# Sixteen of 32 token chunks transposed by DMA instead of TensorE, and the statistics of four of them taken by ScalarE

**Trace summary.** One profiled execution on the slowest core, in us unless ns is written; L12 is line 12 of the kernel. 1 busy time (PEld: TensorE's weight loads), 2 busy tenths in 40 slices (PEclk: granted clock), 3 DMA queues, 4 the chain that ended last, 5 costly groups with the idle time before them and its releaser, 6 DMA issues.

```text
span 2474.3 us, 33929 instructions; the slowest of 8 cores (2472.8 to 2474.3 us)
## 1 busy us (share of the span) xinstructions
PE 2445.0 (99%) x12002; PEld 1132.2 (46%) x12002; DVE 1222.1 (49%) x1560; ACT 554.3 (22%) x801; POOL 197.9 (8%) x378
## 2 busy tenths in 40 slices
PE   7999999999999999999999999999999999999999
PEld 4645444444444444444444444444444444444444
DVE  6844867673333354333345677843333353332364
ACT  5751233331111111111110255411111111111100
POOL 0000000000000000000000000100000000000000
PEclk9999999999999999999999999999999999999999
DMA  8921688755545454555559755555455454545484
GB/s 219 217 40 19 117 144 148 126 96 85 93 85 93 78 94 80 91 87 85 94 97 187 133 86 86 85 95 94 78 93 85 85 90 84 94 83 94 77 157 107
DMA packets 72881, 252.47 MB, mean 102 GB/s; under 512 B 8080, under 2 KB 8336, under 8 KB 72464
## 3 DMA queue, kind: packets, MB, share of 16 engines
q0 software_dynamic: 53712, 195.59, 48.0%
q1 hardware_dynamic: 19008, 54.72, 8.9%
HBM read 426.96 MB, written 18.87 MB: 180 GB/s over the span
## 4 chain that ended last, share of the span: by engine, by line
PE 96%; DVE 2%; issue 1%; DMA 1%; ACT 0%; DVEq 0%; POOL 0%; ACTq 0%; POOLq 0%
PE ps L782 69%; PE ps L655 15%; PE ps L555 3%; PE ps L592 3%; PE ps L569 2%; PE ps L764 2%; PE ps L626 1%; DVE blk L1205 1%; DMA blk<-wkt 1%; PE ps L537 1%; PE ps L508 0%; PE ps L608 0%; DVE tb L1361 0%; PE ps L634 0%; PE ps L580 0%
## 5 line engine op out<-in xcount | busy, mean ns | idle before, releaser
L782 PE MATMUL ps<-blk,ring 128*128 128x512 f16 x8064 | 1742.6, 379 | 7.6 <-DVE tu L1351 3.2
L782 PEld LDWEIGHTS ps<-blk,ring 128*128 128x128 f16 x8064 | 788.4, 98 | 961.1 <-issue 11.8
L655 PE MATMUL ps<-blk,ring 128*128 128x512 f16 x1792 | 391.2, 379 | 3.0 <-DVE tu L1255 2.9
L655 PEld LDWEIGHTS ps<-blk,ring 128*128 128x128 f16 x1792 | 174.8, 98 | 216.0 <-issue 6.1
L1410 DVE TENSOR_TENSOR tb<-ps,ta 128x512 f32<-128x512 f32 x72 | 49.8, 691 | 400.2 <-PE ps L782 400.2
L396 POOL DMA_DIRECT2D ring<-h_t x256 | 135.1, 528 | 1402.5 <-PE ps L782 1247.0
L1420 DVE TENSOR_TENSOR ring<-ring 128x2048 f16<-128x2048 f16 x72 | 88.1, 1224 | 178.1 <-PE ps L782 178.1
L1010 ACT ACTIVATE blk<-ps,cst 128x512 f16<-128x512 f32 x64 | 44.0, 688 | 549.9 <-PE ps L782 549.8
L1361 DVE TENSOR_TENSOR tb<-ps,tb 128x512 f32<-128x512 f32 x72 | 49.8, 692 | 187.3 <-PE ps L782 187.1
L1010 ACT ACTIVATE blk<-ta,cst 128x512 f16<-128x512 f32 x64 | 46.2, 721 | 338.1 <-DVE ta L1358 338.1
L1205 DVE TENSOR_TENSOR blk<-blk 128x2048 f16<-128x2048 f16 x96 | 113.4, 1218 | 4.8 <-ACT blk L1010 3.7
(11 more groups left out here) (103 smaller groups left out, 1313.0 us busy)
## 6 DMA issues: line engine op xcount, KB each, us to landing
ring<-h_t POOLq DMA_DIRECT2D x256, 512.0 KB, 6.2
ring<-w_t POOLq DMA_DIRECT2D x96, 512.0 KB, 9.7
blk<-x_tm SPq DMA_DIRECT2D x32, 512.0 KB, 8.2
blk<-x_fm SPq DMA_DIRECT2D x16, 512.0 KB, 9.5
part_fm<-blk SPq DMA_DIRECT2D x16, 512.0 KB, 5.8
blk<-part_fm SPq DMA_DIRECT2D x32, 256.0 KB, 21.0
out_fm<-blk SPq DMA_DIRECT2D x32, 256.0 KB, 7.9
ring<-wqkv_t POOLq DMA_DIRECT2D x8, 512.0 KB, 11.2
```

The source lines that it names most:

```text
L655: m = pe.matmul(out, left, right, start=(k in (1, 2, 5) and c == 0), stop=(c == 3), skip_group_check=k not in (1, 2, 5))
L782: m = pe.matmul(bank(k, G), w[:, kc * 128:(kc + 1) * 128], chunk(OPERAND[layer][k], kc), start=(first and kc == 0), stop=(kc == 15), skip_ ...
```

**Old kernel.**

- time, undisturbed execution: 2477.34 us
- profiled execution: time, span of the slowest core: 2477.05 us, 2474.3 us
- TensorE busy, share of the span: 2445.0 us, 99%
- VectorE, ScalarE busy: 1222.1 us, 554.3 us
- granted TensorE clock, all eight cores: 1.0
- 60 to 80 us: busy TensorE, VectorE, ScalarE: 20.00, 19.23, 16.98 us
- 60 to 80 us: DMA share, GB/s: 1.01, 256
- 120 to 140 us: busy TensorE, VectorE, ScalarE: 20.00, 6.27, 12.85 us

**Computes.**

```python
xn = layernorm(x)                              # x: (4, 4096, 1024) f32
q, k, v = split(xn @ Wqkv + bqkv)
q, k = q / norm(q), k / norm(k)                # over the 1024 features
kv = sum over tokens of k * v                  # over all 4096 tokens
attn = (q * kv) @ Wout + bout
h = silu(xn @ w1.T * s1) * (xn @ w2.T * s2)    # 4096 wide
h = gelu(h @ h1.T * sh1); h = gelu(h @ h2.T * sh2)
out = x + attn + h @ w3.T * s3
```

**Change tried.** Chunks 16 to 31 are no longer transposed by TensorE and copied by ScalarE: SP's queue issues one DMA transpose from the normalised chunk `xt[g]` to `xT[g % 4]`, once the chunk is normalised and the key form of the chunk four before is done. There are four `xT` buffers instead of six. The mean and variance of chunks 18, 22, 26 and 30 are taken by ScalarE, in two passes over the chunk with accumulation and one small operation between, instead of VectorE's `bn_stats` and `bn_aggr`; what the two passes write besides their sums goes to a slot of the weight ring that no weight has used yet, and the load that would use it waits for them.

```diff
-NXT = 6
+NXT = 4
+OWN = 16
+SCALAR = [18, 22, 26, 30]
+VECTOR = [g for g in range(NCH) if g not in SCALAR]
...
+            def turn_chunk(g):
+                sp.wait_ge(s_xt, g + 1)
+                if g >= OWN + NXT:
+                    sp.wait_ge(s_mm["k"], g - NXT + 1)
+                sp.dma_start_transpose(out=xT[g % NXT].rearrange("p (c t) -> p c t", c=DC), in_=xt[g][:, 0:D]
+                                       ).then_inc(s_turn[g % NXT], 16)
+
-            for g in range(NXS, NCH):
+            for g in range(NXS, NCH + NXS):
                 sp.wait_ge(s_xt, g - NXS + 1)
-                load_tokens(g)
+                if g < NCH:
+                    load_tokens(g)
...
+                if g - NXS >= OWN:
+                    turn_chunk(g - NXS)
...
             def key_form(g):
-                pe.wait_ge(s_ev, g + 1)
+                if g < OWN:
+                    pe.wait_ge(s_ev, g + 1)
+                else:
+                    pe.wait_ge(s_turn[g % NXT], 16 * ((g - OWN) // NXT + 1))
...
             for g in range(NCH):
-                if g + 2 < NCH:
+                if g + 2 < OWN:
                     transpose_chunk(g + 2)
                 key_form(g)
...
+            def measure(g):                      # ScalarE
+                n = SCALAR.index(g)
+                part = part_mean[:, n:n + 1]
+                ac.wait_ge(s_x[g % NXS], 16 * (g // NXS + 1))
+                if n:
+                    ac.wait_ge(s_dev, n)
+                ac.activation(read_only, xs[g % NXS], AF.Identity, scale=f32(1.0 / (32 * D)), accum_out=part
+                              ).then_inc(s_sum, 1)
+                ac.wait_ge(s_sum, 2 * n + 1)
+                ac.activation(mv[:, 2 * g:2 * g + 1], part, AF.Identity, scale=f32(32.0)).then_inc(s_sum, 1)
+                ac.activation(read_only, xs[g % NXS], AF.Square, bias=part, scale=f32(-1.0 / 32),
+                              accum_out=mv[:, 2 * g + 1:2 * g + 2]).then_inc(s_dev, 1)
...
-                if g + 2 < NCH:
+                if g + 2 < OWN:
                     take_chunk(g + 2)
+                if g + 7 in SCALAR:
+                    measure(g + 7)
...
             for g in range(NCH):                 # VectorE
-                if g + 6 < NCH:
+                if g + 6 in VECTOR:
                     measure(g + 6)
...
                 square_sum(g)
-                if g + 6 < NCH:
+                if g + 6 in VECTOR:
                     aggregate(g + 6)
```

More of the change, by code:

```diff
@@ L205, in build_program @@
         rsum_h = at(57088, 2)[:, 0:1]
+        part_mean = small[:, 218:218 + len(SCALAR)]
         mrow = {}
@@ L249, in bank @@
             return ps[:, n * 512:(n + 1) * 512]
+        read_only = slot(7).bitcast(F32)
         def sem(name):
@@ L259, in build_program @@
         s_form = sem("s_form")
+        s_turn = [sem(f"s_turn{j}") for j in range(NXT)]
+        s_sum, s_dev = sem("s_sum"), sem("s_dev")
         s_Bk, s_Bv, s_B, s_kb = sem("s_Bk"), sem("s_Bv"), sem("s_B"), sem("s_kb")
@@ L407, in pool_program @@
                     po.wait_ge(s_mm["k"], 26)
+                    po.wait_ge(s_dev, len(SCALAR))
                 if (kind, i, n) == ("w1", 0, 0):
@@ L420, in pool_program, with scalar_before, vector_before @@
                 load((kind, i, n))
+        def scalar_before(g):
+            return len([c for c in SCALAR if c < g])
+        def vector_before(g):
+            return len([c for c in VECTOR if c < g])
         def out_rows(j, q):
@@ L866, in inverse_deviation @@
                 r = rstd[:, 2 * m:2 * m + 2]
-                ac.wait_ge(s_ag, 2 * m + 2)
+                ac.wait_ge(s_ag, vector_before(2 * m + 2))
+                if scalar_before(2 * m + 2) > scalar_before(2 * m):
+                    ac.wait_ge(s_sum, 2 * scalar_before(2 * m + 2))
+                    ac.wait_ge(s_dev, scalar_before(2 * m + 2))
                 ac.activation(r, mv[:, 4 * m + 1:4 * m + 4:2], AF.Ln, bias=f32(EPS)).then_inc(s_vln, 1)
@@ L889, in take_chunk @@
                 src = area(("T", 0, g)).bitcast(F16).rearrange("p (c t) -> p c t", c=DC)
[L890 to L896, removed]
+                ac.activation(own_tile(g), src, AF.Identity).then_inc(s_ev, 1)
             def key_roots():
@@ L1068, in measure @@
                 ve.wait_ge(s_x[g % NXS], 16 * (g // NXS + 1))
-                if g >= 2:
-                    ve.wait_ge(s_ag, g - 1)
+                n = VECTOR.index(g)
+                if n >= 2:
+                    ve.wait_ge(s_ag, n - 1)
                 for h in range(2):
-                    ve.bn_stats(bn[g % 2][:, 6 * h:6 * h + 6], xs[g % NXS][:, h * 512:(h + 1) * 512]).then_inc(s_bn, 1)
+                    ve.bn_stats(bn[n % 2][:, 6 * h:6 * h + 6], xs[g % NXS][:, h * 512:(h + 1) * 512]).then_inc(s_bn, 1)
             def aggregate(g):
-                ve.wait_ge(s_bn, 2 * g + 2)
-                ve.bn_aggr(mv[:, 2 * g:2 * g + 2], bn[g % 2]).then_inc(s_ag, 1)
+                n = VECTOR.index(g)
+                ve.wait_ge(s_bn, 2 * n + 2)
+                ve.bn_aggr(mv[:, 2 * g:2 * g + 2], bn[n % 2]).then_inc(s_ag, 1)
             def shift(m):
```

**Estimate beforehand.** The prediction took TensorE alone as the bound from about 40 to 110 us, with VectorE taking over in chunks 14 to 25. Its terms, -7.5 + 3.7 + 1 = about -3 us from 2477 us, gave 2474 us, range 2466 to 2500 us.

**Outcome.** Slower: a run takes 1.4% more time than it did.

| | before | after |
|---|---|---|
| time, median | 2477.49 us | 2513.47 us |
| ratio, 95% interval | | 1.0141 [1.0121, 1.0161] |
| profiled execution: time, span of the slowest core | 2477.05 us, 2474.3 us | 2511.24 us, 2509.7 us |
| start of the queries, mean of the eight cores | 115.5 us | 148.5 us |

What follows compares the result with a forecast made beforehand.

Steps and rivals of the forecast that it cites:

- What the 16 transposes on TensorE cost: TensorE's chain, about 40 to 110 us: removing sixteen transposes of 0.47 us each saves 7.5 us, all on the path.
- the size of a transpose: DMA queue: a 256 KB transpose estimated at 4 to 6 us, by half the size of 512 KB of tokens taking 8.2 us.
- some 4.5 us to spare in the loop: Squared sum to key form five chunks later: 10.8 us, about 6.2 us of it work, some 4.5 us remaining for a transpose.
- that 1 us: Loss from DMA transposes outlasting their time in the loop: a microsecond or two possible, entered as +1 us.
- the other side: DMA queue: transposes of 6 us without overlap take 96 us instead of 42, time about 2530 us; slower by over 2%: 0.11.
- VectorE would become the bound: Chunks 14 to 25: VectorE needs 29.5 us against TensorE's 25.8 us, so it takes over and gives back up to 3.7 us.

**Why the prediction was wrong.**

It forecast 2474 us, in a range of 2466 to 2500 us; the kernel takes 2513.47 us.

The main cause of the loss: the transposing DMAs starve beside GpSimd's weight loads, and TensorE waits for them. In the profile of the changed kernel TensorE waits 36.3 us for transposes on the slowest core (32.3 us in the mean of the eight), 21.9 us of it in one piece, while the loads of the value and key weights run. With only those eight loads put off until the last key form, the kernel took 2490.68 us, 22.8 us less; with the bias load put off as well, 2485.82 us.

What the 16 transposes on TensorE cost was read rightly. They were 16 x 0.47 = 7.5 us of the chain, and they are gone. The account of the slowest core: 36.3 us of waits, and key forms at a lower clock. Three stretches of them took 6.79 us for 40 matmuls, 4.21 us for 20 and 8.87 us for 60, where 2.15 us for 20 give 4.30, 2.15 and 6.45: 7.0 us more. 36.3 + 7.0 - 7.5 = 35.8 us, which is by how much the queries begin later there (152.07 us instead of 116.25 us), against 36.0 us measured. The granted clock of these stretches is 0.64, 0.50 and 0.73, after waits of 4.7, 7.9 and 21.9 us, and a key form of 4.21 us at 0.50 is one at the 1.2 GHz level. The prediction had no term for the clock.

The step that failed is the size of a transpose: 4 to 6 us, by half the bytes of a token load that took 8.2 us to land, so that with some 4.5 us to spare in the loop a microsecond or two would be lost. Measured were 3.1 to 27.2 us, with a median of 6.9 us, and 36.3 us of waits in place of that 1 us. Bytes were the wrong measure. From 121 to 139 us the transposes' queue and the weight loads' queue moved 812 packets each, of 256 B against rows of up to 4 KB; 0.21 MB against 2.93 MB. With almost nothing beside them the same transposes moved 0.43 MB in 2 us. With the weight loads cut into rows of 1 KB, the packets of the two queues were nearly equal in number again (1544 and 1535), and the transposes moved 38 instead of 12 KB/us. The token load that served as the yardstick has rows as long as its rivals (4 KB), so by turns of packets it would lose half at most; that last is argued, not run. The Trainium skill, page "DMA: Bandwidth & Descriptors", section "Queues, rings and completion order", says that each DMA engine goes round the queues that have work and takes a whole packet from each; the equal counts agree with it. The page gives a packet several descriptors, while the packets counted here are single rows, so the counts show the turns and not how much one turn holds. The prediction left this out.

The turns do not explain every wait. The transpose behind the wait of 7.9 us was issued only at 91.89 us, when the key form four chunks before had ended and freed its buffer (91.80 us), though its chunk was normalised at 88.11 us: that is the cut from six buffers to four. From 98 to 104 us, beside the bias load, the transposes then moved 537 packets against 64 of the load, at 63 GB/s in all; what held both queues there is not shown. The transpose behind the wait of 21.9 us was not held by a buffer (issued at 115.75 us, buffer free at 114.81 us). The kernel was not run with six buffers and the DMA transposes.

The warning against the estimate stood in the profile before. From 100 to 120 us GpSimd issued eight loads. They are those of the value weights, which wait for the 26th key form, and behind them those of the key weights, which wait for the last normalised chunk as well. The DMA share was 0.81 there and 0.54 from 120 to 140 us:

```profile
100.00:120.00 20.00, 20.00 (x187) 12.16 (x186) 11.71 (x24) 9.70 (x14) 4.24 (x8) 1.00 0.81 120
120.00:140.00 20.00, 20.00 (x94) 9.10 (x93) 6.27 (x15) 12.85 (x12) 0.00 (x0) 1.00 0.54 94
```

They cost nothing then: TensorE was busy for 20.00 of 20 us in both windows. The change put sixteen urgent transfers beside them.

The prediction named the other side correctly in kind: if a transpose takes 6 us of its queue the time is about 2530 us. But it gave the reason as transposes that don't overlap each other, and a chance of 0.11 to more than 2%; the 1.4% that came lay above its range without any such limit.

That VectorE would become the bound and give back up to 3.7 us can't be read from the changed kernel, where VectorE waits 44.8 us for TensorE. The statistics on ScalarE are not the cause of the loss: alone, with TensorE's transposes and ScalarE's copies in place, they cost some 4 us (2481.73 us; the queries began 5.8 us later), and with the DMA transposes but without them the kernel was slower still, 2522.54 us.

What stays open: with the biases, values and keys loaded after the last key form the kernel is 8.3 us above the one before, though TensorE has 7.5 us less to do. In the mean of the eight cores the last transpose on TensorE starts 1.6 us later there, TensorE then idles for 8.6 us (7.1 us of it for DMA transposes), its matmuls up to the queries take 4.2 us more than the same matmuls before (from 80 to 100 us their granted clock is 0.74 to 0.91), and the queries take 1.2 us more, on most cores behind the late bias load; less the 7.5 us that is 8.1 us. So nearly all of the 8.3 us has its place, but why the transposes are still late is not shown. Some stall with no weight load beside them: on the slowest core they moved 0.11 MB from 100 to 102 us, and 0.37 MB in the next 2 us. Moving the query loads ahead of the transposes as well shortened the transposes but delayed the token loads (2486.42 us, no gain). Whether the rest could be had by another order of loads was not tried.

**What to carry to other kernels.**

Before work is moved from an engine to a DMA, list the transfers that run in the same stretch and aren't urgent: they can become the new critical path's rivals, and the first thing to move is their issue time. Where a transfer of short rows (here 256 B) shares the DMA engines with one of long rows (4 KB), count packets and not bytes. A wait that idles TensorE can be paid a second time, in slower matmuls behind it: here 36.3 us of waits brought 7.0 us more.

**What the runs showed of the hardware that had not been expected.**

While the weight loads and the transposes both had work over a longer stretch, their queues moved nearly equal numbers of packets, whatever their sizes: 812 and 812 with rows of up to 4 KB against 256 B, 1544 and 1535 with 1 KB against 256 B. On one stretch of the slowest core, beside the bias load, they did not (64 and 537 packets). With transposes almost alone the DMA engines moved 239 GB/s in the mean of 2 us, some 220 GB/s of it the transposes' 0.43 MB; beside the loads the transposes had 0.21 MB in 18 us, 12 GB/s. The Trainium skill, page "Advanced Engine Details and Errata", section "X-Bar Transpose (TRN2)", expects 350 to 400 GB/s per core for transposes; here the finest slices of that stretch in which only transposes moved reached 302 GB/s, so the measurement stays below the page.

SP's queue is held as well: issuing one transpose took 1.2 us at the least and 19.3 us at the most. The last one was issued at 138.5 us, though ScalarE had normalised the last chunk by 120 us.

```profile
L464 SPq DMA_TRANSPOSE blk<-blk x16: 1231/1811/19302, 69.5 to 138.5; - x16
```
